# A router's VectorE operations in another order: two chains alternate, and waits name the operation that is read

## The edit

VectorE's three functions of a batch are split into steps, and the steps of the slots of batch q - 1 stand between those of the scales and logits of batch q. A wait now names the operation whose result is read (`after_own`), in place of a wait for the newest operation; counts for other engines are added by the operation itself, no longer by a separate instruction behind a wait. The sums of the logits (`raw_logits`), which give the banks back, come after the first step of the slots and the reciprocal. The operations and their shapes are the same.

```diff
+            def mark(name, ins):
+                own.n[0] += 1
+                ins.then_inc(S["dve_own"], 1)
+                at_own[name] = own.n[0]
+            def after_own(name):
+                dve.wait_ge(S["dve_own"], at_own[name])
...
-                xl(last)
-                dve.sem_inc(S["std_need"], 1)
-                for h in halves:
+                last.then_inc(S["std_need"], 1)
+            def raw_logits(q, nt=4, r=P):
+                dve.wait_ge(S["std_need"], q + 1)
+                for h in range((nt + 1) // 2):
...
-                xl(nc.vector.reciprocal(scl[0:r, q % 2, 0:nt], row_all[0:r, first_tile(q):first_tile(q) + nt, DEV]))
+                mark("scale", nc.vector.reciprocal(scl[0:r, q % 2, 0:nt], row_all[0:r, first_tile(q):first_tile(q) + nt, DEV]))
+            def shifts(q, nt=4, r=P):
+                after_own("scale")
...
+            def own_slots(q, nt=4, r=P):
+                after_own("slots")
+                mark("bases", TT(base18[:, :], ...))
+                mark("chosen", TT(sel[0:r, 0:nt, :], ...))
+            def add_slots(q, nt=4, r=P):
+                after_own("chosen")
...
+            def two_best(q, nt=4, r=P):
+                after_own("logits")
                 for t in range(nt):
-                    last = nc.vector.max(top[0:r, t, :], lg[0:r, t, :])
-                xl(last)
+                    mark(("best", t), nc.vector.max(top[0:r, t, :], lg[0:r, t, :]))
                 for t in range(nt):
+                    after_own(("best", min(t + 1, nt - 1)))
                     last = nc.vector.max_index(topi[0:r, t, :], top[0:r, t, :], lg[0:r, t, :])
-                xl(last)
...
-                xl(last)
-                dve.sem_inc(S["msk_ready"], 1)
+                last.then_inc(S["msk_ready"], 1)
...
             for q in range(NG12 + 1):
                 if q < NG12:
-                    sum_rows(q + 1, *group(q + 1))
-                norm_scales(q, *group(q))
+                    sum_rows(q + 1, *next_)
                 if q > 0:
-                    place_rows(q - 1, *group(q - 1))
-                choose(q, *group(q))
+                    slots_of_ranks(q - 1, *before_it)
+                invert(q, *now)
+                if q < NG12:
+                    raw_logits(q + 1, *next_)
+                if q > 0:
+                    own_slots(q - 1, *before_it)
+                shifts(q, *now)
+                scale_logits(q, *now)
+                if q > 0:
+                    add_slots(q - 1, *before_it)
+                add_biases(q, *now)
+                if q > 0:
+                    give_slots(q - 1, *before_it)
+                two_best(q, *now)
+                choices(q, *now)
```

More of the change, by code:

```diff
@@ L1971, in _ @@
             dve.wait_ge(S["tables"], 1)
+            at_own = {}
+            def mark(name, ins):
[4 more added lines that the diff above has]
+                dve.wait_ge(S["dve_own"], at_own[name])
             def sum_rows(q, nt=4, r=P):
                 b, at = q % 2, first_tile(q)
-                halves = range((nt + 1) // 2)
                 dve.wait_ge(S[f"xt{b}"], (q // 2) * 16 + 16)
-                for h in halves:
+                for h in range((nt + 1) // 2):
                     m = min(2, nt - 2 * h)
@@ L1986, in sum_rows @@
                     last = TT(row_all[0:r, at + 2 * h:at + 2 * h + m, MEAN], ps[0:r, 0:m, AVG], mv[0:r, at + 2 * h:at + 2 * h + m, 0], ALU.add)
-                xl(last)
-                dve.sem_inc(S["std_need"], 1)
-                for h in halves:
+                last.then_inc(S["std_need"], 1)
+            def raw_logits(q, nt=4, r=P):
+                b = q % 2
+                dve.wait_ge(S["std_need"], q + 1)
+                for h in range((nt + 1) // 2):
                     m = min(2, nt - 2 * h)
@@ L1992, in sum_rows, with invert @@
                        ALU.add).then_inc(S["x2_done"], 1)
-            def norm_scales(q, nt=4, r=P):
+            def invert(q, nt=4, r=P):
                 dve.wait_ge(S["std_done"], q + 1)
@@ L2000, in norm_scales, with slots_of_ranks @@
                     .then_inc(S["scl_ready"], 1)
[L2002 to L2006, removed]
+            def slots_of_ranks(q, nt=4, r=P):
+                dve.wait_ge(S["rank_psum"], q + 1)
+                mark("slots", TT(slot18[0:r, 0:nt, :], bank[6][0:r, 0:nt * 2 * NR].rearrange("p (t e) -> p t e", t=nt),
+                                 over_tiles(base18[0:r, :], nt), ALU.add))
@@ new lines, in own_slots @@
+            def own_slots(q, nt=4, r=P):
+                after_own("slots")
+                mark("bases", TT(base18[:, :], bank[6][:, 4 * 2 * NR:5 * 2 * NR], base18[:, :], ALU.add))
+                mark("chosen", TT(sel[0:r, 0:nt, :], ohb[0:r, 0:nt, :], slot18[0:r, 0:nt, :], ALU.mult))
+            def add_slots(q, nt=4, r=P):
+                after_own("chosen")
+                mark("summed", nc.vector.tensor_reduce(slotf[0:r, 0:nt, :].rearrange("p t c -> p (t c)"),
+                                                       sel[0:r, 0:nt, :].rearrange("p t (c e) -> p (t c) e", c=2), AX_X, ALU.add))
@@ new lines, in give_slots, with scale_logits, add_biases @@
+            def give_slots(q, nt=4, r=P):
+                after_own("summed")
+                nc.vector.tensor_copy(slot_all[0:r, first_tile(q):first_tile(q) + nt, :], slotf[0:r, 0:nt, :]).then_inc(S["slot_ready"], 1)
+            def scale_logits(q, nt=4, r=P):
+                after_own("scale")
+                mark("scaled", TT(lg[0:r, 0:nt, :], raw[0:r, q % 2, 0:nt, :], scl[0:r, q % 2, 0:nt].rearrange("p (t a) -> p t a", a=1).broadcast_to([r, nt, NX]), ALU.mult))
+            def add_biases(q, nt=4, r=P):
+                after_own("scaled")
+                mark("logits", TT(lg[0:r, 0:nt, :], lg[0:r, 0:nt, :], over_tiles(brB[0:r, :], nt), ALU.add))
@@ L2013, in choose, with choices @@
-                TT(topd[0:r, first_tile(q):first_tile(q) + nt], top[0:r, 0:nt, 1], top[0:r, 0:nt, 0], ALU.subtract)
+                mark("found", last)
+                mark("apart", TT(topd[0:r, first_tile(q):first_tile(q) + nt], top[0:r, 0:nt, 1], top[0:r, 0:nt, 0], ALU.subtract))
+            def choices(q, nt=4, r=P):
+                after_own("found")
                 for c in range(2):
@@ L2031, in _ @@
             sum_rows(0, *group(0))
+            raw_logits(0, *group(0))
             for q in range(NG12 + 1):
+                now, before_it, next_ = group(q), group(q - 1), group(q + 1)
                 if q < NG12:
-                    sum_rows(q + 1, *group(q + 1))
-                norm_scales(q, *group(q))
+                    sum_rows(q + 1, *next_)
                 if q > 0:
-                    place_rows(q - 1, *group(q - 1))
-                choose(q, *group(q))
+                    slots_of_ranks(q - 1, *before_it)
[13 more added lines that the diff above has]
+                choices(q, *now)
@@ L2039, in _ @@
+            after_own("apart")
             dve.sem_inc(S["wexp_need"], 1)
-            place_rows(NG12, *group(NG12))
+            slots_of_ranks(NG12, *group(NG12))
+            own_slots(NG12, *group(NG12))
+            add_slots(NG12, *group(NG12))
+            give_slots(NG12, *group(NG12))
             tl = own
             regs = 2 * NR - 1
+            after_own("bases")
             tl(TT(upto[:, :], base18[:, :], start18[:, :], ALU.subtract))
```

## What the kernel has to compute

```python
def _L0_ffn_ref(x, gamma, beta, Wr, br, W1, b1, W2, b2):   # E = 8, K = 2, D = 256, H = 512; x is 6250 x 256
    xn = (x - mu) * jax.lax.rsqrt(var + EPS) * gamma + beta
    logits = jnp.einsum('bsd,de->bse', xn, Wr) + br
    top_vals, top_idx = jax.lax.top_k(logits, K)
    w = jax.nn.softmax(top_vals, axis=-1)
    ...
    for e in range(E):
        h = jax.nn.gelu(jnp.einsum('bsd,dh->bsh', xn, W1[e]) + b1[e], approximate=False)
        y_e = jnp.einsum('bsh,hd->bsd', h, W2[e]) + b2[e]
        y = y + y_e * w_full[..., e, None]
x = x + _L0_ffn_ref(_layernorm(x, axis=-1)[None], ...)[0]
```

## Where the time went without the edit

| | |
|---|---|
| median of 3 runs | 759.97 us (754.88 to 760.59) |
| the profiled execution | 756.14 us, span 754.3 us |
| busy, of the span | PE 86%, DVE 66%, ACT 59%, POOL 54% |
| the router's products on PE (L2543) | from 253.5 to 314.3 us of the span |
| DVE's last choice (L2015) | 324.2 us |
| DVE's table of tiles there (L2063) | 329.3 us |
| last send of a row's best choice (POOL L897) | starts at 333.87 us |

### Profiler output for the unedited kernel

How to read it: one execution, slowest core, us unless ns; L and a number is a source line. 1 busy time by engine, 2 the same in 40 slices (tenths; PEclk the granted TensorE clock), 3 DMA queues, 4 the chain that set the end, 5 groups by cost and what they waited for, 6 DMA issues and landing times.

```text
span 754.3 us, 18066 instructions
## 1 busy us (share of the span) xinstructions
PE 646.4 (86%) x4083; PEld 550.6 (73%) x4084; DVE 500.2 (66%) x1870; ACT 442.5 (59%) x1218; POOL 407.1 (54%) x494
## 2 busy tenths in 40 slices
PE   6579799854488998609999999999979999999996
PEld 4356567632376765408998999899969999999996
DVE  5899658679867588834454444444446777777775
ACT  6447676567223287826665666566646666666663
POOL 7773778136230257751776676532336666666655
PEclk8879899975599999958999999999999999999999
DMA  7902112426610156642453334322223333333332
GB/s 199 259 9 78 24 33 26 122 77 216 187 36 1 57 161 199 204 159 67 134 153 117 120 120 129 96 68 64 67 70 92 104 104 109 99 95 105 105 92 66
DMA packets 60747, 79.70 MB, mean 106 GB/s; under 512 B 15719, under 2 KB 49381, under 8 KB 60319
## 3 DMA queue, kind: packets, MB, share of 16 engines
q1 hardware_dynamic: 45145, 43.27, 20.4%
q0 software_dynamic: 14976, 35.38, 14.3%
q10 hardware_dynamic: 576, 0.54, 0.2%
HBM read 47.53 MB, written 33.13 MB: 107 GB/s over the span
## 4 chain that ended last, share of the span: by engine, by line
PE 59%; DVE 22%; issue 7%; DMA 5%; ACT 3%; POOL 2%; SPq 1%; DVEq 1%; POOLq 0%; ACTq 0%
PE banks L2591 21%; PE banks L2601 20%; PE banks L2217 4%; PE banks L2196 3%; PE banks L2582 3%; PE banks L2543 2%; DVE R L1985 2%; DMA R<-send_d 2%; DVE R L1727 1%; DMA first_d<-R,dest_now 1%; DVE R L1405 1%; DVE topi L2011 1%; DVE R L1742 1%; DVE R L1300 1%; DMA R<-in_x_dram 1%
## 5 line engine op out<-in xcount | busy, mean ns | idle before, releaser
L2591 PE MATMUL banks<-R 128*128 128x128 f32 x1696 | 209.7, 277 | 2.3 <-ACT R L1249 2.3
L2591 PEld LDWEIGHTS banks<-R 128*128 128x128 f32 x1696 | 200.5, 194 | 3.1 <-ACT R L1249 3.1
L2601 PE MATMUL banks<-R 128*128 x848 | 200.4, 379 | 0.0
L1262 ACT ACTIVATE R<-banks,b1c 128x128 f32<-128x128 f32 x424 | 142.8, 364 | 52.4 <-PE banks L2591 52.2
L2601 PEld LDWEIGHTS banks<-R 128*128 128x128 f32 x848 | 153.1, 190 | 16.4
L1249 ACT ACTIVATE R<-banks,bet_c,gam_c 128x128 f32<-128x128 f32 x212 | 85.4, 453 | 106.1 <-PE banks L2582 103.8
L2104 DVE COPY R<-R 128x1024 f32 x106 | 74.5, 703 | 77.3 <-PE banks L2591 59.3
L897 POOL DMA_INDIRECT send_d<-R,slot_all x98 | 98.0, 1000 | 48.5 <-issue 40.1
L910 POOL DMA_INDIRECT first_d<-R,dest_now x54 | 60.2, 1116 | 92.3 <-DVE R L2109 80.0
L919 POOL DMA_INDIRECT R<-first_d,get_now x52 | 53.6, 1031 | 50.9 <-DVE get_now L2086 46.7
L910 POOL DMA_INDIRECT out_dram<-R,dest_now x52 | 64.4, 1238 | 30.2 <-issue 27.0
(11 more groups left out here) (542 smaller groups left out, 981.3 us busy)
## 6 DMA issues: line engine op xcount, KB each, us to landing
R<-send_d SPq DMA_DIRECT2D x106, 131.0 KB
R<-in_L_ffn_W_dram SPq DMA_DIRECT2D x16, 512.0 KB, 4.7
R<-in_x_dram SPq DMA_DIRECT2D x14, 512.0 KB, 4.2
R<-in_x_dram SPq DMA_DIRECT2D x5, 1024.0 KB, 11.1
send_d<-zrow SPq DMA_DIRECT2D x14, 131.0 KB, 2.6
send_d<-R,slot_all POOLq DMA_INDIRECT x98
erec_d<-R SPq DMA_DIRECT2D x1, 1400.0 KB
rec_d<-R SPq DMA_DIRECT2D x1, 1400.0 KB
```

The lines of the kernel that those rows point to most:

```text
L1262: last = nc.scalar.activation(hT[b][:, c, :], bank[2 + 2 * b + c // 2][:, (c % 2) * P:(c % 2 + 1) * P], ACT.Gelu, bias=b1c[:, bass.ds(e, 1 ...
L2591: last = mm(bank[2 + 2 * b + c // 2][:, (c % 2) * P:(c % 2 + 1) * P], w1c[b][:, kb, c * P:(c + 1) * P], xmT[b][:, kb * P:(kb + 1) * P], st ...
L2601: last = mm(bank[6 + b][:, 0:D], hT[b][:, c, :], w2s[:, bass.ds(e, 1), c, :].rearrange("p a h -> p (a h)"), start=(c == 0), stop=(c == H / ...
```

## Forecast, written ahead of the run

The prediction took GpSimd's one-by-one sends, not VectorE, to end the router stage. About 1.9 us from gaps and some 0.4 us from an earlier start made about 2.3 us: 757.7 us, between 754.0 and 760.5.

## Measured

Change in run time: -0.57%.

The changed kernel takes 753.83 us (median of 12 runs, 750.51 to 756.45) against 758.72 us for the kernel before, run beside it (754.84 to 762.16): ratio 0.9943, 95% interval 0.9921 to 0.9965. The two medians lie 4.9 us apart; by the ratio, on which all that follows rests, the change is worth 4.3 us of 759.97, between 2.7 and 6.0, which is 755.6 us on the footing of the prediction. Forecast were 2.3 us less, 757.7 us.

What follows compares the result with a forecast made beforehand.

Steps and rivals of the forecast that it cites:

- GpSimd is almost full and bounds the gain: Router: GpSimd's 47 steps from second to last send take 62.34 us, at least 59.2; at most 3.1 us can be had.
- a wait for the operation just ahead costs about 0.12 us each time: VectorE, router: waiting operations start about 0.21 us after the one ahead, others 0.08; some ten places, 10 x 0.12 us.
- VectorE's own batch would be about 4.2 us and TensorE would hold it at 4.7: Router, per four tiles: VectorE falls from about 5.4 to 4.2 us; TensorE's tiles and ranks then set about 4.7.
- The term of 1.2 us that would stay: GpSimd's sends: 11 batch beginnings still at 0.41 us instead of 0.30 keep 1.2 us; about 1.9 us go.
- The earlier start, 0.4 us: First full batch's slots given some 0.4 us earlier, since the VectorE operations ahead of them no longer stand apart.
- both terms of the sum: About 1.9 us from gaps before GpSimd's sends and some 0.4 us from earlier first slots, together about 2.3 us.
- The way to a slower kernel that was named: Slots behind two logits operations, TensorE's banks freed later: each of twelve batches reaches GpSimd 0.1 us later, about 761.2 us.
- everything behind the last send moves as a whole: After GpSimd's last send in the router, all that follows moves earlier by about 2.3 us.

## Review

### Why the prediction was right, and its sum too small

The main cause: VectorE's batch in the router fell from 5.39 to 4.33 us, but the end of the router is set by GpSimd, which sends the tiles one by one, 1.27 us apart. What reaches the end is only what GpSimd had been waiting for VectorE: the gaps in its train of sends (from the second to the last 62.34 us before, 59.58 after) and the later start of that train (8.61 us from TensorE's first count of ranks before, 7.30 after). Together 4.07 us, and the kernel became 4.3 us faster (ratio 0.9943, interval 0.9921 to 0.9965).

- **That GpSimd is almost full and bounds the gain: right.** The prediction put the most that the gaps can give at 3.1 us (47 steps of 1.26 us in place of 62.34 us); 2.76 went, which is all the gaps there were: without them a step took 1.268 us, a little more than the 1.26 reckoned with. VectorE's last choices came 61.5 us behind the first count of ranks before and 49.4 after, so VectorE gained 12.1 us, of which about 8 do not reach the last send. With the old order and only the new waits, VectorE's batch was 4.68 us, 0.35 us longer than with the whole change, and the train of sends took 59.69 us, the time of the kernel the same within its interval (0.9937).
- **That a wait for the operation just ahead costs about 0.12 us each time: right, and it is the waits that count.** With the new order and the old waits VectorE's batch stayed at 5.36 us, the train at 61.99 us, and the ratio was 0.9995 (0.9973 to 1.0016). With the new waits in the old order it was 0.9937. The prediction took the alternation and the waits as one; the alternation alone is worth nothing here. On top of the waits it lets the train of sends begin 0.56 us earlier by the trace (7.30 us behind the first count of ranks against 7.86), which the times do not tell apart; the rest of the VectorE time that it saves, GpSimd does not pass on. The new waits are two things, waits that name an operation and counts that the operation adds itself, and no run took them apart.
- **That VectorE's own batch would be about 4.2 us and TensorE would hold it at 4.7: right in kind, both about 0.4 us too long.** The batch is 4.33 us, the step from one of TensorE's counts of ranks to the next (287.23, 291.56 and 295.90 us), and VectorE waits in it for TensorE's products. With 0.60 us more work on VectorE it was 4.39 us, without such waits in the rows, so VectorE's own work is some 3.8 us (an estimate: 4.39 less 0.60).
- **The term of 1.2 us that would stay: wrong.** The prediction took 0.41 us in place of 0.30 at the beginning of a batch as GpSimd's own cost when it does not wait for VectorE. It was a short wait for VectorE. In the kernel before, the slots of one batch, its first send, and the slots of the next batch:

  ```profile
  281.46 0.37 DVE L2029 CAST slot_all<-slotf 128x8 uint32<-128x8 f32 x1
  ...
  282.61 0.96 POOL L897 DMA_INDIRECT send_d<-R,slot_all  x1 [0.75 <-DVE slot_all L2029]
  ...
  286.87 0.17 DVE L2029 CAST slot_all<-slotf 128x8 uint32<-128x8 f32 x1
  ```

  The send with 0.75 us ahead of it starts 0.78 us behind the end of the copy of its slots, and so does the send at 287.82 us, which has 0.41 us ahead of it and no engine named. In all nine batches that began late it is 0.78 or 0.79 us. After the change the slots were copied at least 1.29 us before the send ahead had ended, every beginning costs 0.30 or 0.31 us, and 2.76 us went instead of 1.9.
- **The earlier start, 0.4 us: too small by 0.9.** The start measures 1.31 us. The reason given, that the operations ahead of the slots no longer stand apart, holds for 0.54 us of it. Before the change, from the second half of a batch's sums to the slots of the first full batch:

  ```profile
  268.24 0.16 DVE L1983 TENSOR_TENSOR raw<-banks,stdv 128x16 f32<-128x16 f32 x1
  ...
  270.55 0.17 DVE L2029 CAST slot_all<-slotf 128x8 uint32<-128x8 f32 x1
  ```

  and after it:

  ```profile
  270.10 0.17 DVE L1993 TENSOR_TENSOR raw<-banks,stdv 128x16 f32<-128x16 f32 x1 [0.54 <-PE banks L2604]
  ...
  271.87 0.17 DVE L2042 CAST slot_all<-slotf 128x8 uint32<-128x8 f32 x1
  ```

  That is 2.31 us before and 1.77 after. The other 0.78 us was left out of the forecast: VectorE was already behind TensorE in the kernel before and came to that half 5.32 us after the first count of ranks, without a wait; after the change it comes 4.54 us after it, and stands waiting for TensorE's product. With the change only in the first three passes the start was early by the same 1.31 us and the gaps stayed (62.00 us, ratio 0.9974); with the change only from the fourth pass on the start was as before (8.62 us) and the gaps were gone (59.50 us, ratio 0.9945).

So both terms of the sum pointed the right way and were too small, the first because a wait for VectorE was taken for GpSimd's own cost, the second because VectorE's lateness was left out: 1.9 + 0.4 = 2.3 us forecast, 2.76 + 1.31 = 4.07 us in the trace. The way to a slower kernel that was named, slots given later because they stand behind two operations of the logits, shows only with the new order and the old waits (9.15 us to the second send instead of 8.61); it cost nothing that can be measured.

By busy share alone VectorE, and not GpSimd, would have been taken for the engine that sets the end: in the stretch from 267 to 325 us of the kernel before, VectorE was busy 50.11 us and GpSimd 39.70 of 58, though GpSimd's sends set the end. GpSimd looks less busy than it is, since 0.30 us of each 1.27 us step is issue and not counted as busy. The Trainium skill, in "Perfetto Trace Analysis", section "Identifying the Most-Contended Engine", names the engine with the highest occupancy as the one to work on first. This trace agrees only as far as VectorE's batch was longer than GpSimd's four sends, 5.39 against 5.07 us; from there on the engine with less occupancy is the limit.

What is left open: the difference between 4.07 us in the trace and 4.3 us in the times lies within the interval, as do the differences between the kernels with the whole change, with the waits alone, with the added work and with the change only from the fourth pass on. That the two terms are 1.31 and 2.76 us therefore rests on the traces; the times show only that each alone makes the kernel faster. That everything behind the last send moves as a whole holds within 0.9 us: from the start of that send to the end of the span it is 420.4 us in the trace before and 421.3 us after, and the cause of this difference was not looked for.

### What to carry to other kernels

In a chain of short operations, wait for the operation whose result is read, as late as the program allows, and let the last operation itself count for other engines; do this before reordering anything, since the new order with waits for the newest operation brought nothing here. When an engine in a stage gets faster, look for the next engine by its step from start to start, issue included, and not by its busy share: what the stage gains ends where that engine has no gaps left. A gap a little longer than the usual one, put down to issue, can be a wait that was met a moment too late: see whether the start keeps a constant distance from the end of the operation that it may have waited for, here 0.78 us.

### What the runs showed of the hardware

A wait for the operation just issued on VectorE cost 0.12 to 0.13 us each: 0.27 and 0.21 us from start to start with it, 0.14 and 0.09 without, for the same operations on 128x72 and 128x4 elements. The Trainium skill, in "VectorE: DVE Perf Modes", section "The DRAIN you can't avoid", says that the next operation does not start until the pipeline is empty, that one which is not held starts earlier, and that with eight copies a semaphore after each cost nothing extra. The traces agree that an operation without a wait starts earlier: after the change one starts at 292.66 us, while the one ahead (292.52 us, for 0.22 us) still runs. On the semaphore the measurement here differs: the same operations in the same order with other waits took 4.68 us a batch instead of 5.39, so for operations as short as these the waits do cost time.

GpSimd's indirect sends of 128 rows follow each other 1.27 us apart when nothing holds them (0.96 us busy and 0.30 us of issue). A send whose slots are copied late starts 0.78 to 0.82 us behind the end of that copy, whether GpSimd stood idle for 2.6 to 3.5 us or was still at the send ahead.
